# Single token tiles up to the twelfth, six factor groups, and residual additions behind the counter sums

## The edit

The tiles 8 to 11 of the first sequence get normalising steps of their own, as the tiles 0 to 7 have, and the factor group of tiles 8 to 11 becomes two groups of two. The lists of VectorE, ScalarE and GpSimd are written in a new order to match. The four spreads of the counter sums stand at the FFN steps 8, 9, 12 and 13 in place of 4, 5, 8 and 9. VectorE takes the statistics of the second sequence's tiles 0 and 1 before similarity rows 14 and 15, and those of tiles 2 and 3 with the first `column_math` before the spread sums are copied; all of these stood behind the first four `soft_in` steps. GpSimd's additions of b2 to the residual tiles wait until VectorE has split the counter sums (`sum_split`), in both sequences. `loads_before` moves up unchanged, and the counts of the factor groups follow `NF`. SyncE's wait before the second sequence's tiles 0 and 1 falls from 16 normalised tiles to 13 and 14, behind the loads of the first four residual tiles, which still wait for 16.

```diff
@@ -21,11 +21,12 @@
 NT = 4
 LAG = 3
 ZCAP = 30.0
-SCALES = tuple((i, i + 1) for i in range(8)) + ((8, 10), (10, 12), (12, 14), (14, 16))
-ROW_AT = (3, 5, 7, 9, 12)
-SPREAD_AT = (4, 5, 8, 9)
+SCALES = tuple((i, i + 1) for i in range(12)) + ((12, 14), (14, 16))
+ROW_AT = (3, 5, 7, 9, 10, 12)
+SPREAD_AT = (8, 9, 12, 13)
 SIM_BUFS = 12
-FACTORS = ((0, 4), (4, 6), (6, 8), (8, 12), (12, 16))
+FACTORS = ((0, 4), (4, 6), (6, 8), (8, 10), (10, 12), (12, 16))
+NF = len(FACTORS)
...
@@ -243,7 +248,7 @@
         for g in range(4):
             for j in range(4):
                 if g == 0 and j < 2:
-                    e.wait_ge(xn_full[0], 16)
+                    e.wait_ge(xn_full[0], 13 + j)
                 elif j < 2:
                     e.wait_ge(xn_full[1], 4 * g - 2 + j + 1)
                 else:
...
@@ -623,9 +624,14 @@
         e.wait_ge(set_done, 1)
         for b in range(NB):
             if b == 0:
-                for i in range(4):
-                    tile_stats(i)
-                    scale_square(i)
+                tile_stats(0)
+                scale_square(0)
+                tile_stats(1)
+                scale_square(1)
+                tile_stats(2)
+                scale_square(2)
+                tile_stats(3)
+                scale_square(3)
                 r_squared(0)
                 tile_stats(4)
                 scale_square(4)
@@ -641,28 +647,37 @@
                 scale_square(7)
                 r_squared(2)
                 sim_row(0, 3)
+                tile_stats(8)
+                scale_square(8)
                 sim_row(0, 4)
-                tile_stats(8)
                 tile_stats(9)
-                scale_square(8)
+                scale_square(9)
                 sim_row(0, 5)
-                tile_stats(10)
-                tile_stats(11)
-                scale_square(9)
                 r_squared(3)
                 sim_row(0, 6)
-                tile_stats(12)
-                sim_row(0, 7)
-                tile_stats(13)
+                tile_stats(10)
                 scale_square(10)
-                sim_row(0, 8)
-                tile_stats(14)
-                tile_stats(15)
+                tile_stats(11)
                 scale_square(11)
                 r_squared(4)
+                sim_row(0, 7)
+                tile_stats(12)
+                sim_row(0, 8)
+                tile_stats(13)
+                scale_square(12)
+                tile_stats(14)
                 sim_row(0, 9)
-                for i in range(10, 16):
-                    sim_row(0, i)
+                tile_stats(15)
+                scale_square(13)
+                r_squared(5)
+                sim_row(0, 10)
+                sim_row(0, 11)
+                sim_row(0, 12)
+                sim_row(0, 13)
+                stats(1, 0, 0, loads_before(0, False))
+                sim_row(0, 14)
+                stats(1, 1, 1, loads_before(1, False))
+                sim_row(0, 15)
             else:
                 e.memset(acc, 0.0).then_inc(acc_zero, 1)
                 for i in range(16):
@@ -671,6 +686,10 @@
                 row_total(b, g)
             row_counters(b)
             whole_sums(b)
+            if b == 0:
+                stats(1, 2, 0, loads_before(2, False))
+                stats(1, 3, 1, loads_before(3, False))
+                column_math(0)
             for k in range(4):
                 counters(b, k)
             if b == 0:
@@ -679,9 +698,10 @@
                 for q in range(4):
                     soft_in(b, t, q)
                 if b == 0:
-                    for i in range(4 * t, 4 * t + 4):
-                        stats(1, i, i % 2, loads_before(i, False))
-                    column_math(t)
+                    if t > 0:
+                        for i in range(4 * t, 4 * t + 4):
+                            stats(1, i, i % 2, loads_before(i, False))
+                        column_math(t)
                     normalise(4 * t)
                     normalise(4 * t + 1)
                 e.wait_ge(q_full[0], 4 * b + t + 1)
@@ -722,7 +742,7 @@
 
         def r_copy(b, m):
             j0, j1 = FACTORS[m] if b == 0 else (4 * m, 4 * m + 4)
-            e.wait_ge(rb_full, 5 * b + m + 1)
+            e.wait_ge(rb_full, NF * b + m + 1)
             e.copy(bc[:, j0 * 128:j1 * 128], qbank[1][:, 0:(j1 - j0) * 128]).then_inc(rb_copied, 1)
 
         def below(b, i):
@@ -781,50 +801,54 @@
         inv_root(6)
         normalise(6)
         transposed(0, 5)
+        r_copy(0, 1)
         inv_root(7)
         normalise(7)
-        r_copy(0, 1)
         transposed(0, 6)
         r_root(2)
         inv_root(8)
         normalise(8)
+        below(0, 1)
         transposed(0, 7)
+        r_copy(0, 2)
+        inv_root(9)
         normalise(9)
-        r_copy(0, 2)
-        below(0, 1)
         below(0, 2)
+        below(0, 3)
         transposed(0, 8)
-        below(0, 3)
+        r_root(3)
         below(0, 4)
-        inv_root(9)
-        r_root(3)
+        transposed(0, 9)
+        inv_root(10)
         normalise(10)
-        transposed(0, 9)
         below(0, 5)
+        r_copy(0, 3)
+        transposed(0, 10)
+        inv_root(11)
         normalise(11)
-        transposed(0, 10)
-        inv_root(10)
-        r_copy(0, 3)
+        r_root(4)
         below(0, 6)
+        r_copy(0, 4)
+        transposed(0, 11)
+        inv_root(12)
         normalise(12)
-        transposed(0, 11)
-        inv_root(11)
-        r_root(4)
         below(0, 7)
         below(0, 8)
+        transposed(0, 12)
+        inv_root(13)
+        r_root(5)
         normalise(13)
-        transposed(0, 12)
         below(0, 9)
+        r_copy(0, 5)
+        transposed(0, 13)
+        normalise(14)
         below(0, 10)
-        r_copy(0, 4)
-        normalise(14)
-        transposed(0, 13)
         below(0, 11)
+        transposed(0, 14)
         normalise(15)
-        transposed(0, 14)
-        gelu_table()
         below(0, 12)
         transposed(0, 15)
+        gelu_table()
         below(0, 13)
         below(0, 14)
         below(0, 15)
@@ -915,33 +939,36 @@
         r_parts(2)
         bias(8)
         add_below(0, 1)
+        bias(9)
+        r_parts(3)
+        load_u1()
         add_below(0, 2)
-        load_u1()
         add_below(0, 3)
         add_below(0, 4)
-        bias(9)
-        r_parts(3)
         load_v1(0)
+        bias(10)
+        load_v1(1)
         add_below(0, 5)
-        load_v1(1)
-        bias(10)
-        add_below(0, 6)
-        load_v1(2)
         bias(11)
         r_parts(4)
+        load_v1(2)
+        add_below(0, 6)
+        bias(12)
+        load_v1(3)
         add_below(0, 7)
-        load_v1(3)
+        bias(13)
+        r_parts(5)
         add_below(0, 8)
         load_u2(0)
         add_below(0, 9)
         load_u2(1)
         add_below(0, 10)
         load_u2(2)
+        load_u2(3)
         add_below(0, 11)
-        load_u2(3)
         load_w2(0)
+        load_w2(1)
         add_below(0, 12)
-        load_w2(1)
         load_w2(2)
         load_w2(3)
         add_below(0, 13)
@@ -959,6 +986,7 @@
             e.wait_ge(x_full[slot], 16 * ((2 if slot < 4 else 1) + n // 4 + 1))
             e.tensor_tensor(out=slots[slot], in0=slots[slot], in1=b2b[:, :], op=ADD).then_inc(res_ready, 1)
 
+        e.wait_ge(sum_split, 4)
         add_b2(0)
         add_b2(1)
         for n in range(31):
...
@@ -970,6 +998,7 @@
             if n == 15:
                 for i in range(1, 16):
                     add_below(1, i)
+                e.wait_ge(sum_split, 8)
```

More of the change, by code:

```diff
@@ L218, in build_program, with loads_before @@
     b2bc, _ = bass.broadcast_tensor_aps(b2[0:1, :], b2b[:, :])
+    def loads_before(i, again):
+        g, j = i // 4, i % 4
+        return 16 * (2 + 4 * g + (2 if again else 0) + j // 2 + 1)
     def res_slot(n):
@@ L281, in r_rows @@
             e.wait_ge(r_split[b], m + 1)
-            if 5 * b + m > 0:
-                e.wait_ge(rb_copied, 5 * b + m)
+            if NF * b + m > 0:
+                e.wait_ge(rb_copied, NF * b + m)
             if b == 1:
@@ L368, in ffn @@
                         e.wait_ge(qc_done[1], 4 * b + t)
-                    e.wait_ge(rb_copied, 5 + t if b == 0 else 9)
+                    e.wait_ge(rb_copied, NF + t if b == 0 else NF + 4)
                     if 4 * b + t == 0:
@@ L542, in copied_for @@
         def copied_for(b, i):
-            return 9 if b == 1 else next(m for m, (_, j1) in enumerate(FACTORS) if i < j1) + 1
+            return NF + 4 if b == 1 else next(m for m, (_, j1) in enumerate(FACTORS) if i < j1) + 1
         def row_total(b, g):
@@ L604, in normalise @@
                             scalar2=biasn[1][:, i:i + 1], op0=MUL, op1=ADD).then_inc(xn_full[1], 1)
-        def loads_before(i, again):
-            g, j = i // 4, i % 4
-            return 16 * (2 + 4 * g + (2 if again else 0) + j // 2 + 1)
         def out_tile(b, i):
```

## What the kernel has to compute

```python
x = LayerNorm(data)                                 # 16 x 2048 x 1024, eps 1e-5
sq = jnp.sum(x * x, axis=-1, keepdims=True)
normed = x * jax.lax.rsqrt(jnp.maximum(sq, 1e-12))
sim = jnp.einsum('bnd,bmd->bnm', normed, normed)    # 2048 x 2048 for each sequence
counter = jnp.sum(jax.nn.relu(sim), axis=-1, keepdims=True)
counter = jax.nn.softplus(counter @ W1 + b1)        # 1024 features a token
attn = jnp.concatenate([x, counter], axis=-1) @ W2  # W2: 2048 x 1024
P = x @ U1                                          # rank 256
H = jax.nn.gelu(P @ V1 + fb1, approximate=True)     # 4096 wide
ffn = (H @ U2) @ V2 + b2
out = data + attn + ffn
```

## The kernel as it stood

| what | value |
| --- | --- |
| time, median of 3 (lowest 672.52) | 673.39 us |
| profiled execution, its own time | 669.92 us |
| its span, slowest core (core 3) | 668.4 us |
| TensorE (PE) busy | 643.5 us, 96% |
| VectorE (DVE) busy | 319.9 us, 48% |
| ScalarE (ACT) busy | 373.9 us, 56% |
| GpSimd (POOL) busy | 192.2 us, 29% |
| TensorE busy, 10 to 60 us | 41.3 of 50 us |
| TensorE busy, 60 to 110 us | 50.0 of 50 us |
| TensorE busy, 110 to 120 us | 8.4 of 10 us |
| TensorE busy, 140 to 160 us | 18.6 of 20 us |
| granted TensorE clock, 50 to 60 us | 0.83 of full |
| granted TensorE clock, other stretches up to 180 us | 1.00 |

### One profiled run, no edit

One profiled execution on the slowest core, in us unless ns is written; L12 is line 12 of the kernel. 1 busy time (PEld: TensorE's weight loads), 2 busy tenths in 40 slices (PEclk: granted clock), 3 DMA queues, 4 the chain that ended last, 5 costly groups with the idle time before them and its releaser, 6 DMA issues.

```text
span 668.4 us, 10575 instructions; the slowest of 8 cores (665.1 to 668.4 us)
## 1 busy us (share of the span) xinstructions
PE 643.5 (96%) x3280; PEld 306.7 (46%) x3280; DVE 319.9 (48%) x667; ACT 373.9 (56%) x516; POOL 192.2 (29%) x192
## 2 busy tenths in 40 slices
PE   2988999999999999999999999999999999999998
PEld 1544544444444444444445544444444444444443
DVE  5775369862664285447424444671270335126131
ACT  4776745781677188537812444578157618815750
POOL 2158993002400510240034667100330150033001
PEclk9998999999999999999999999999999999999999
DMA  8848999153531544155233000000340050034003
GB/s 245 294 62 119 166 220 165 35 183 103 212 128 64 186 152 166 45 185 182 96 118 134 2 1 1 0 1 1 107 145 1 19 201 33 0 98 155 1 8 120
DMA packets 25270, 69.43 MB, mean 104 GB/s; under 512 B 2688, under 2 KB 7808, under 8 KB 25216
## 3 DMA queue, kind: packets, MB, share of 16 engines
q1 hardware_dynamic: 12384, 43.02, 20.1%
q0 software_dynamic: 12688, 25.69, 16.3%
q10 hardware_dynamic: 144, 0.03, 0.0%
HBM read 61.40 MB, written 16.78 MB: 117 GB/s over the span
## 4 chain that ended last, share of the span: by engine, by line
PE 84%; DVE 9%; issue 3%; DMA 2%; ACT 1%; POOL 0%; DVEq 0%; ACTq 0%; POOLq 0%; SPq 0%
PE s L395 17%; PE s L381 16%; PE q L349 15%; PE s L341 15%; PE s L312 14%; PE s L388 4%; PE s L324 2%; DVE bnout L471 2%; DMA stage<-x 2%; DVE csum L553 1%; PE tb L275 1%; DVE bnout L472 1%; DVE bc L561 1%; ACT xT L702 1%; DVE stage L586 1%
## 5 line engine op out<-in xcount | busy, mean ns | idle before, releaser
L842 ACT ACTIVATE hb<-s,fb1c 128x512 bf16<-128x512 f32 x256 | 172.0, 689 | 101.1 <-PE s L341 100.7
L341 PE MATMUL s<-pT,v1sb 128*128 128x512 bf16 x512 | 148.4, 379 | 0.0
L349 PE MATMUL q<-hb,u2sb 128*128 128x512 bf16 x512 | 148.4, 379 | 0.0
L312 PE MATMUL s<-xT 128*128 128x512 bf16 (+3 forms) x640 | 123.2, 353 | 3.5 <-DVE hb L538 2.0
L968 POOL DMA_DIRECT2D out<-stage x31 | 17.8, 573 | 363.0 <-DVE stage L616 358.1
L395 PE MATMUL s<-w2sb,cf 128*128 128x512 bf16 x512 | 117.0, 379 | 0.0
L381 PE MATMUL s<-w2sb,xT 128*128 128x512 bf16 x512 | 117.0, 379 | 0.0
L616 DVE TENSOR_TENSOR stage<-s,stage 128x512 f32<-128x512 f32 x64 | 42.0, 687 | 125.0 <-PE s L395 125.0
L312 PEld LDWEIGHTS s<-xT 128*128 128x128 bf16 x640 | 60.4, 99 | 62.6 <-issue 7.1
L960 POOL TENSOR_TENSOR stage<-stage,b2b 128x1024 f32<-128x1024 f32 x32 | 76.0, 2378 | 43.7 <-DMA stage<-x 43.5
L886 POOL TENSOR_TENSOR cf<-cf,scaled 128x512 f32<-128x512 f32 (+2 forms) x72 | 77.5, 1094 | 30.0 <-ACT scaled L738 29.4
(11 more groups left out here) (74 smaller groups left out, 463.6 us busy)
## 6 DMA issues: line engine op xcount, KB each, us to landing
stage<-x SPq DMA_DIRECT2D x80, 512.0 KB, 4.4
out<-stage POOLq DMA_DIRECT2D x31, 512.0 KB, 3.3
w2sb<-W POOLq DMA_DIRECT2D x8, 512.0 KB, 23.0
v1sb<-V POOLq DMA_DIRECT2D x4, 512.0 KB, 6.0
u2sb<-U POOLq DMA_DIRECT2D x4, 512.0 KB, 9.3
b2b<-b SPq DMA_DIRECT2D x1, 512.0 KB, 13.0
u1sb<-U POOLq DMA_DIRECT2D x1, 512.0 KB, 7.5
v2sb<-V POOLq DMA_DIRECT2D x1, 512.0 KB, 28.3
```

Of the source, the lines that this page charges most:

```text
L312: ins = e.matmul(sbank[bank][:, 0:w], own[:, dc * 512 + s_ * 128:dc * 512 + (s_ + 1) * 128], other[:, dc * 512:dc * 512 + w], start=(dc == ...
L341: ins = e.matmul(sbank[bank][:, :], v1sb[:, rc * 4096 + fc * 128:rc * 4096 + (fc + 1) * 128], pT[t][:, rc * 512:(rc + 1) * 512], start=(rc ...
L349: ins = e.matmul(qbank[rc][:, :], u2sb[:, fc * 256 + rc * 128:fc * 256 + (rc + 1) * 128], hbf[fc % 4][:, :], start=(fc == 0), stop=(fc == 31))
L842: e.activation(out=hbf[fc % 4][:, :], in_=sbank[bank][:, :], func=AFT.Gelu_apprx_tanh, bias=fb1c[:, fc:fc + 1]).then_inc(s_free[bank], 1)
```

## Timing with the edit

New time over old: 1.018, so slower.

The changed kernel took 684.97 us at the median, against 673.66 us for the kernel before, 11.3 us more. Each median is over four runs, of which one (794.34 and 692.23 us) was in a slower state of the chip; without these two the medians are 684.48 and 673.39 us. The measured ratio without them is 1.018, with a 95% interval of 1.0156 to 1.0203, and the medians give 1.017, so the change costs 1.7% to 1.8%.

What follows compares the result with a forecast made beforehand. TensorE was taken as the bound, busy 643.5 of 668.4 us. Gains of 6.4 us less a 4 us stall gave 2.4 us net, so 673.4 - 2.4 = 671.0 us, range 665.5 to 676.0.

Steps and rivals of the forecast that it cites:

- the gains, 6.4 us: TensorE waits in about the first 150 us that the change should remove: 2.0 + 1.5 + 1.6 + 1.3 us.
- the stall of 4 us: Before row 15, TensorE stands with four banks full while VectorE awaits the second sequence's tile 0; costs 4 us.
- early gain of 2.0 + 1.5 us: First sequence: single tiles and sixth factor group remove TensorE's 2.0 us bank wait and about 1.5 of 3.9 us tile waits.
- GpSimd's waiting would free VectorE: At the counter sums: VectorE's 9.44 us product of 16 columns ends some 5 us sooner when GpSimd's residual additions wait.
- late gains of 1.6 and 1.3 us: TensorE's waits for split counter sums (1.6 us) and the second sequence's normalised tile (1.3 us) both go.
- strongest way to the other side: Second sequence's tile lands later behind weight loads moved forward; TensorE stands 10 us, about 679 us; no chance of its own.

## Afterwards

### Why the prediction was wrong

It forecast 671.0 us, 2.4 us faster; the measured time is 684.97 us, 11.3 us slower. It named the mechanism that decides the outcome, a stall of TensorE behind a load that has not landed, and gave it 4 us. **The main cause of the slowdown is that stall, and it is 9.4 to 15.8 us long, 12.2 us on average over the cores.** Moving the loads of the second sequence's tiles 0 and 1 ahead of four residual loads, with all else of the change in place, took the time from 685.0 to 670.9 us. Two terms of the sum were mis-sized: the stall, 4 us against 14.1 us, and the gains, 6.4 us against the 1.4 us by which the kernel with the stall removed beat the kernel before.

- **The term that failed is the stall of 4 us.** The prediction had the tile's load issued near 77 us, landed at 91 and TensorE standing from 86.5 to 92.5 us, and then cut these 6 us to 4 "since loads may move earlier". They moved later. On the slowest core TensorE stopped at 86.5 us as forecast, but the load was issued at 83.1 us (6.1 us later than forecast) and took 16.75 us to land (2.75 us longer), and TensorE started 2.5 us after that and not 1.5: 15.8 us. Two things made the issue late. The first of the six loads was issued at 76.0 us, where it was 72.0 before on the same core, because ScalarE's new list puts the sixteenth tile's normalising behind the copy of the fifteenth tile's transposes. And the three issues behind it took 2.04 to 2.29 us each. With the two statistics moved in the kernel before, and nothing else, TensorE's stall was 6.3 us on average and the time 5.5 us longer: the uncut 6 us was right for that case.
- **The stall also costs the clock.** The prediction had no term for it. After 15.8 us without a matmul TensorE came back with 7 matmuls in 3.15 us; before the stall it did 32 in 6.64 us. The granted clock was 0.55 in 90 to 100 us and 0.60 in 100 to 110 us. On the core that is slowest after, the waits grew by 12.0 us and the span by 16.1 us.
- **The early gain of 2.0 + 1.5 us did not come.** The 2.0 us wait for VectorE did vanish with the single tiles, on all cores. But TensorE's waits for normalised tiles behind the first one rose, on the slowest core from 3.8 us (12.9 - 9.1) to 6.2 us (17.0 - 10.8). Over all eight cores TensorE's waits behind its first start and outside the stall, up to the counter sums, were 7.8 us on average before and 7.7 us after. The largest that came is one of 4.03 us before tile 10: its bias stands in GpSimd's list behind the additions of rows 2 to 4 and two weight loads, and ScalarE waited 5.20 us for it. With the stall removed and this bias moved forward the 4 us were gone, and 3.3 us for the next factor group stood in their place, 669.4 us against 670.9 us, each 0.2% under the kernel before of its own comparison. The prediction counted which waits the finer steps remove and not that each new step needs its own place in GpSimd's list.
- **That GpSimd's waiting would free VectorE came out in size, though no run moved that wait alone.** The product of 16 columns and the four products behind it took 13.9 to 14.2 us together before, on every core, beside GpSimd's additions, and 6.8 to 7.3 us with the tile loads first. Which of the two steps is stretched differs from core to core: the first took 9.4 to 9.7 us on four cores before, and 0.2 us on the other four, where the second took 13.9 to 14.0 us. On the slowest core of each kernel VectorE had split the sums at 110.7 us, against 115.2 us before: 4.5 us sooner, where "some 5 us" was forecast. The Trainium skill (SBUF — State Buffer, "SBUF: two separate sides") says that GpSimd and a VectorE operation with two SBUF inputs share a port pair as an exclusive lock, held for a whole instruction. The trace agrees in kind: these products have two inputs, and they are stretched when GpSimd runs one addition after another.
- **But little came of it**, since the sums were not what TensorE waited for, beyond 1.6 us. With the spreads four steps later, VectorE used none of the time won. With the statistics put back behind them and the spreads left late, it stood 7.06 us for the first spread, TensorE later stood 4.5 to 5.1 us for the second sequence's tile 0, and the kernel took 677.3 us. With the spreads put back as well it took 671.6 us. In the full change this second cost is hidden, as those statistics stand ahead of the spreads.
- **The late gains of 1.6 and 1.3 us came**: both waits are absent after, and with the tile loads first as well, on every core. They are too small beside a 12 us stall. With the tile loads first, on four of the eight cores a wait of 2.5 to 2.6 us for VectorE's copies of the spread sums took their place, which may be part of why that kernel gains only 1.4 us.
- **The strongest way to the other side had the right outcome and only a part of the reason.** It named a later landing, a stand of 10 us and 679 us, and blamed weight loads that move forward; the forecast's range ended at 676.0 us, below it. The tile did land later. But with the eight loads of W2 taken away from that stretch the stall was 10.5 us on average in place of 12.2, in a single run, while the place in SyncE's list was worth 14.1 us. Its price was low by a further 2 us of wait, by the clock, and by the early gains that it still counted.

How long the five loads would take by bandwidth alone can be estimated. Five tiles are 5 x 0.524 = 2.6 MB. The Trainium skill (DMA: Bandwidth & Descriptors, "Bandwidth") says that with both cores of an HBM domain streaming each gets about half of the domain, some 358 GB/s; by that figure an estimate is 7.3 us. This case's trace shows the slowest core moving less, 219 and 230 GB/s in the two stretches from 80 to 100 us, weight loads included; at the mean of both the same bytes are 11.7 us. The tile landed 23.8 us after the first issue (76.0 to 99.85 us): from 76 to 100 us the queue of the weight loads took 64.2% of the 16 DMA engines' span and that of the x loads 37.9%. What share of the landing is bandwidth and what is queueing was not separated further.

### What to carry to other kernels

Before a step that waits for a load is moved forward in an engine's list, find when the load is issued, by the list of the engine that issues it, and what stands ahead of it there. A weaker wait on a load does nothing while a stronger one stands in front of it in the same list. When an engine's list is reordered, look also for what other engines' loads wait on it: here, by the traces, one normalising step that moved behind one copy had the loads issued 4 us later. An engine that frees a small ring of banks can be late only by what the ring holds, here four chunks, written in 6.64 us; whatever it waits for beyond that is paid by the engine that sets the time, and paid again in the clock. And where steps are cut finer, each gets a place in every engine's list, or the wait only changes its name.

### What the runs showed of the hardware

SyncE's issues of 512 KB loads are quick at first and then not always: in the changed kernel the first took 0.33 us on every core and each of the next three 0.46 to 2.36 us, so the place behind four of them cost 2.3 to 7.1 us before the tile's own load was asked for.

VectorE's product of 16 columns, started at 94.36 us on the slowest core of the kernel before, stood until 103.80 us beside GpSimd. GpSimd ran four additions from 94.49 us and three more from 99.12 us, of which the last began at 103.73 us:

```profile
103.90 4.52 DVE L561 TENSOR_TENSOR bc<-identbf,csum 128x512 f32<-128x512 bf16 x4
94.49 4.67 POOL L886 TENSOR_TENSOR cf<-cf,scaled 128x512 f32<-128x512 f32 x4
99.12 6.94 POOL L960 TENSOR_TENSOR stage<-stage,b2b 128x1024 f32<-128x1024 f32 x3
```

So it was held not for one instruction of GpSimd but across six in a row. On four of the eight cores the product came through in 0.2 us and the step behind it was held instead, as on core 7:

```profile
91.17 0.17 DVE L553 TENSOR_TENSOR csum<-csum,nr 128x16 f32<-128x16 f32 x1
91.45 13.89 DVE L561 TENSOR_TENSOR bc<-identbf,csum 128x512 f32<-128x512 bf16 x4
```

In the same place of the kernel with the tile loads first, where GpSimd has only its last additions of the similarity rows to do, the product took 0.17 us and the four two-input products behind it 6.65 us:

```profile
94.96 0.17 DVE L559 TENSOR_TENSOR csum<-csum,nr 128x16 f32<-128x16 f32 x1
95.24 6.65 DVE L567 TENSOR_TENSOR bc<-identbf,csum 128x512 f32<-128x512 bf16 x4
```

Both steps together took 13.9 to 14.2 us before and 6.8 us there. What counts is the sum of the steps, and not which one is stretched.
